# A graph layer and its feed-forward part on one core: the dense stage in another order of its engines, half of its weights loaded under the attention, the row tables made beside the first gathers

**Profiler page.** How to read it: one execution, slowest core, us unless ns; L and a number is a source line. 1 busy time by engine, 2 the same in 40 slices (tenths; PEclk the granted TensorE clock), 3 DMA queues, 4 the chain that set the end, 5 groups by cost and what they waited for, 6 DMA issues and landing times. The chain is left out here.

```text
span 3942.1 us, 71458 instructions
## 1 busy us (share of the span) xinstructions
PE 2884.9 (73%) x15113; PEld 2243.4 (57%) x15113; DVE 3198.6 (81%) x6531; ACT 2036.2 (52%) x8383; POOL 1887.4 (48%) x1919
## 2 busy tenths in 40 slices
PE   1464347777777777777777777777758888988887
PEld 1453335655555555555555556565546676767676
DVE  9999968998999999999999999999955656565554
ACT  2232236666666666666666666666632222222222
POOL 1000057777777777777777777777720000000000
PEclk9766669899999989998899998989968899989899
DMA  3211156666666666666666666666640000000000
GB/s 104 92 62 50 43 165 196 193 196 196 194 195 194 196 196 196 195 196 195 196 196 196 196 196 193 194 196 196 198 109 15 23 19 20 21 18 21 18 21 11
DMA packets 315324, 523.29 MB, mean 133 GB/s; under 512 B 97969, under 2 KB 192290, under 8 KB 314934
## 3 DMA queue, kind: packets, MB, share of 16 engines
q0 software_dynamic: 144800, 409.84, 36.1%
q1 hardware_dynamic: 170262, 111.13, 9.8%
HBM read 551.96 MB, written 33.57 MB: 149 GB/s over the span
## 5 line engine op out<-in xcount | busy, mean ns | idle before, releaser
L660 POOL DMA_INDIRECT big<-kv_rows,att_idx x1810 | 1818.2, 1005 | 988.6 <-issue 517.6
L789 PE MATMUL att_sums_ps<-att_onehot,att_ev 128*128 128x128 f32 x7240 | 1104.0, 305 | 0.5
L789 PEld LDWEIGHTS att_sums_ps<-att_onehot,att_ev 128*128 128x128 f32 x7240 | 966.7, 211 | 41.9 <-issue 11.7
L868 ACT ACTIVATE att_ev<-big,att_e_act 128x32 f32<-128x32 f32 x2896 | 653.3, 308 | 34.9 <-PE att_sums_ps L792 20.2
L734 DVE TENSOR_TENSOR att_prod<-big,att_q_ps 128x1280 f32<-128x1280 f32 x362 | 534.3, 1476 | 57.3 <-DMA big<-kv_rows,att_idx 42.0
L740 DVE TENSOR_REDUCE att_raw<-att_prod 128x40 f32<-128x1280 f32 x362 | 537.7, 1485 | 0.0
L1141 POOL TENSOR_TENSOR mlp_rstd<-mlp_var,mlp_minus_half 125x2 f32<-125x2 f32 x75 | 51.9, 692 | 947.7 <-DVE mlp_var L1179 947.7
L704 DVE TENSOR_TENSOR att_ev<-big,att_e_ps 128x512 f32<-128x512 f32 x724 | 488.1, 674 | 12.4 <-issue 11.1
L837 PE MATMUL att_max_ps<-ident,att_rowmax 128*16 128x128 f32 x362 | 107.0, 296 | 388.2 <-DVE att_rowmax L753 388.1
L837 PEld LDWEIGHTS att_max_ps<-ident,att_rowmax 128*16 128x16 f32 x362 | 33.8, 93 | 518.4 <-issue 494.9
L810 PE MATMUL att_q_ps<-att_q,att_hotT 128*128 128x256 f32 x724 | 287.4, 483 | 1.0 <-ACT att_hotT L877 1.0
(11 more groups left out here) (197 smaller groups left out, 4765.6 us busy)
## 6 DMA issues: line engine op xcount, KB each, us to landing
att_q<-q_rows SPq DMA_DIRECT2D x362, 128.0 KB, 3.4
big<-kv_rows,att_idx POOLq DMA_INDIRECT x1810
kv_rows<-order_qkv SPq DMA_DIRECT2D x48, 256.0 KB, 2.0
mlp_h<-h_rows SPq DMA_DIRECT2D x25, 250.0 KB
mlp_xr<-in_x_dram SPq DMA_DIRECT2D x25, 250.0 KB
out_dram<-mlp_res SPq DMA_DIRECT2D x25, 250.0 KB
big<-in_x_dram SPq DMA_DIRECT2D x6, 1024.0 KB
q_rows<-order_qkv SPq DMA_DIRECT2D x48, 128.0 KB, 1.7
```

The source lines that it names most:

```text
L660: pool.indirect_dma_start(out=kv[b][:, j, :], out_offset=None, in_=K.kv_dram, in_offset=bass.IndirectOffsetOnAxis(ap=idx[:, u, j:j + 1], a ...
L789: nc.tensor.matmul(att_ps[u % 2][:, k, :], ev[u % 2][:, j, k * P:(k + 1) * P], onehot[:, u, :], start=j == 0, stop=j == SL - 1)
L868: last = nc.scalar.activation(ev[u % 2][:, j, h * S.HD:(h + 1) * S.HD], kv[b][:, j, D + h * S.HD:D + (h + 1) * S.HD], ACT.Copy, scale=e_ac ...
```

**Starting point.**

- time, median of 3 runs (lowest to highest): 3950.26 us (3942.21 to 3953.42)
- the profiled execution: time, span: 3943.9 us, 3942.1 us
- busy over the span: PE, DVE, ACT, POOL: 73%, 81%, 52%, 48%
- granted clock of TensorE over the span: 0.88 of full speed
- order stage, up to the first load of an attention table: 0 to 513 us
- attention stage, up to the first load of a dense weight: 513 to 2912 us
- dense stage: 2912 to 3942 us

**Reference program.**

```python
def gnn(h, pairs):                       # h = layernorm(x), pairs = (src, dst)
    q, k, v = split((h @ W_qkv).reshape(nV, 8, 96), 3)
    scores = einsum('phi,phi->ph', q[src], k[dst]) / sqrt(32)
    m = segment_max(scores, src)
    e = exp(scores - m[src])
    att = segment_sum(e / segment_sum(e, src)[src] * v[dst], src)
    pre = layer_norm(att @ W_o + h, ln1_g, ln1_b)
    return layer_norm(gelu(pre @ W_i) @ W_out2 + pre, ln2_g, ln2_b)   # W_i: 256 x 1024

def ffn(x):                              # 4 experts, the best 2 of each node count
    shared = mlp(x, 256 -> 256 -> 128 -> 256)
    all_out = [mlp(x, 256 -> 128 -> 64 -> 256) for each expert]
    topv, topi = top_k(softmax(x @ gW + gb), 2)
    return shared + sum(all_out[topi] * softmax(topv))

x = x + gnn(layernorm(x), stack([src, dst], axis=1))
x = x + ffn(layernorm(x))
```

**Change tried.** In the dense stage DVE does `first_norm(g+1)` ahead of `second_norm(g)`. PE does `project(g+1)` between the wide layer (`pre @ W_i`) and the down layer (`@ W_out2`) of group g, issues its transposes apart from the work that reads them, and writes the output of the experts in another order; the wide layer waits for one result of group g - 2 instead of for both. ACT does the first exponential of the gates behind the four gelus. `W_o`, `W_i`, `W_out2` and the gains are loaded in the last two tiles of the attention, into memory that is free by then; the other weights are loaded behind the first rows of the dense stage and waited for in its step 1, and the bias is folded by POOL. The row tables are made at the start of the attention stage instead of the end of the order stage, and POOL's gathers wait for the slots alone. The rest of the file's functions keeps its form; names of buffers move to shared memory (`over_values`).

```diff
-        xs = [sb(f"x{b}", [P, L], F32) for b in range(2)]
+        xs = [K.wide[:, b * L:(b + 1) * L] for b in range(2)]
...
-            sp.wait_ge(row_nodes, 1)
-            table = K.node_table[1:1 + S.GROUPS * L].rearrange("(g r) -> g r", r=L)
-            for i in range(SL):
-                count = len(range(i, P, SL))
-                sp.dma_start(table[0:count, STARTS[i]:STARTS[i] + COUNTS[i]], row_f[i:P:SL, 0:COUNTS[i]])\
-                  .then_inc(nodes_out, 16)
-            sp.wait_ge(nodes_out, 16 * (SL + 1))
-            for c, (t0, rows) in enumerate(CHUNKS):
-                sp.dma_start(tile_rows[0:rows, c, :],
-                             bass.AP(K.node_table.tensor, t0 * P, [[P, rows], [1, P + 1]])).then_inc(rows_in, 16)
-            sp.wait_ge(flags, 1)
-            for c, (t0, rows) in enumerate(CHUNKS):
-                sp.dma_start(K.flag_table[t0 * P:(t0 + rows) * P].rearrange("(t p) -> t p", p=P), flag[0:rows, c, :])\
-                  .then_inc(flags_out, 16)
-            sp.dma_start(K.flag_table[S.ROWS:S.ROWS + 1].rearrange("(p c) -> p c", p=1),
-                         flag[0:1, 0, 0:1]).then_inc(flags_out, 16)
-            sp.wait_ge(flags_out, 16 * (len(CHUNKS) + 1))
...
+            def load_flags(i, u):
+                t = MB * i + u
                 sp.dma_start(flags[:, u, :],
                              K.flag_table[bass.ds(t * P, P + 1)].rearrange("(o c) -> o c", o=1).to_broadcast([H2, P + 1]))\
-                  .then_inc(tabled[u], 16)
+                  .then_inc(flags_in[u], 16)
+
+            def early_weights():
+                def load(into, source):
+                    sp.dma_start(into, source).then_inc(K.weights, 16)
+
+                load(K.w_o[:], A.w_o.rearrange("(k p) n -> p k n", p=P))
+                load(K.w_i[:], A.w_i.rearrange("(k p) n -> p k n", p=P))
+                load(K.w_2[:], A.w_out2.rearrange("(k p) n -> p k n", p=P))
+                for n, v in enumerate((A.ln1_g, A.ln1_b, A.ln2_g, A.ln2_b)):
+                    load(K.gains[:, n, :], v.rearrange("(o n) -> o n", o=1).to_broadcast([P, D]))
+
+            def row_tables():
+                sp.wait_ge(K.row_nodes, 1)
+                table = K.node_table[1:1 + S.GROUPS * S.L].rearrange("(g r) -> g r", r=S.L)
+                for n in range(SL):
+                    count = len(range(n, P, SL))
+                    sp.dma_start(table[0:count, S.STARTS[n]:S.STARTS[n] + S.COUNTS[n]],
+                                 K.row_f[n:P:SL, 0:S.COUNTS[n]]).then_inc(nodes_out, 16)
+                sp.wait_ge(nodes_out, 16 * SL)
+                for c, (t0, rows) in enumerate(CHUNKS):
+                    sp.dma_start(K.tile_rows[0:rows, c, :],
+                                 bass.AP(K.node_table.tensor, t0 * P, [[P, rows], [1, P + 1]])).then_inc(rows_in, 16)
+                sp.wait_ge(flagged, 2)
+                for c, (t0, rows) in enumerate(CHUNKS):
+                    sp.dma_start(K.flag_table[t0 * P:(t0 + rows) * P].rearrange("(t p) -> t p", p=P),
+                                 flag[0:rows, c, :]).then_inc(flags_out, 16)
+                sp.dma_start(K.flag_table[S.ROWS:S.ROWS + 1].rearrange("(p c) -> p c", p=1),
+                             flag[0:1, 0, 0:1]).then_inc(flags_out, 16)
+                sp.wait_ge(first_ok, 1)
+                window(0, 0)
+                window(0, 1)
+                sp.wait_ge(flags_out, 16 * (len(CHUNKS) + 1))
+
+            for u in range(NB):
+                tables(0, u)
+            row_tables()
+            for u in range(NB):
+                load_flags(0, u)
 
             def step(i, u):
-                tables(i, u)
-                if has(i, u, 2):
+                if has(i, u, NB):
+                    tables(i, u)
+                    load_flags(i, u)
+                if has(i, u, 4):
                     window(*before(i, u, 2))
+                if isinstance(i, int) and i == T // MB and u == 0:
+                    early_weights()
...
-                pool.wait_ge(tabled[u], 32 * (i + 1))
+                pool.wait_ge(tabled[u], 16 * (i + 1))
...
+            dve.wait_ge(rows_in, 16 * len(CHUNKS))
+            nc.vector.tensor_tensor(flag[:], K.tile_rows[:, :, 1:P + 1], K.tile_rows[:, :, 0:P], ALU.not_equal)\
+                .then_inc(flagged, 1)
+            dve.wait_ge(flagged, 1)
+            nc.vector.tensor_single_scalar(flag[:], flag[:], S.NEG, ALU.mult).then_inc(flagged, 1)
+            dve.wait_ge(nodes_turned, 1)
+            nc.vector.tensor_copy(node_f[:], node_ps).then_inc(nodes_ok, 1)
+            dve.wait_ge(nodes_ok, 1)
+            nc.vector.tensor_copy(K.first_i[:], node_f[0:1, :]).then_inc(first_ok, 1)
+            dve.wait_ge(firsts, 1)
+            nc.vector.tensor_tensor(K.local[:], node_f[:], first_ps, ALU.subtract).then_inc(locals_, 1)
+            dve.wait_ge(locals_, 1)
...
+            act.wait_ge(first_ok, 1)
...
+    def over_values(parts, *dims):
+
+        n = math.prod(dims)
+        flat = K.big[0:parts, used[0]:used[0] + n]
+        used[0] += n
+        assert used[0] <= S.NB * S.SL * 2 * S.D
+        if len(dims) == 2:
+            return flat.rearrange("p (a b) -> p a b", a=dims[0])
+        return flat.rearrange("p (a b c) -> p a b c", a=dims[0], b=dims[1])
+
     NE, E1, E2 = A.e_w1.shape[0], A.e_w1.shape[2], A.e_w2.shape[2]
...
+            fetch(0, 0, False)
             load(s_w1[:], A.s_w1.rearrange("(k p) n -> p k n", p=P))
             load(s_w2[:], A.s_w2.rearrange("(k p) n -> p k n", p=P))
             load(s_w3[:], A.s_w3)
...
-            for i, v in enumerate((A.ln1_g, A.ln1_b, A.ln2_g, A.ln2_b)):
-                load(gains[:, i, :], v.rearrange("(o n) -> o n", o=1).to_broadcast([P, D]))
...
-            fetch(0, 0, False)
             fetch(1, 1, False)
...
+                if more:
+                    power(first_power(g + 1))
                 if not is_int(g, GR):
-                    power(3 * g + 2)
-                    power(3 * g + 3)
-                if more:
-                    power(3 * g + 4)
+                    power(second_power(g))
+                    power(second_power(g) + 1)
+                if is_int(g, 0):
+                    pool.wait_ge(weights, WEIGHTS)
+                    pool.sem_inc(turns_pool, 1)
+                    pool.wait_ge(rstds, 4)
+                    bias3 = e_w3[E2:E2 + 1]
+                    nc.gpsimd.tensor_tensor(bias3, bias3, s_b3[E2:E2 + 1, :].unsqueeze(1).to_broadcast([1, NE, D]),
+                                            ALU.add).then_inc(folded, 1)
+                    pool.wait_ge(folded, 1)
...
-            dve.wait_ge(weights, WEIGHTS)
-            bias3 = e_w3[E2:E2 + 1]
-            nc.vector.tensor_tensor(bias3, bias3, s_b3[E2:E2 + 1, :].unsqueeze(1).to_broadcast([1, NE, D]),
-                                    ALU.add).then_inc(folded, 1)
+            dve.wait_ge(K.weights, S.WEIGHTS)
...
                 if back:
                     gates(g - 1, c)
+                if more:
+                    first_norm(g + 1, 1 - b, c)
                 if not is_int(g, GR):
                     second_norm(g, b, c)
-                if more:
-                    first_norm(g + 1, 1 - b, c)
                 if back:
                     gate_weights(g - 1, c)
                     finish(g - 1, 1 - b, c)
...
+            def turn_pre(g, b):
                 pe.wait_ge(pres, g + 1)
-                turn(pre[:, b], 2 * g + 1)
+                if not is_int(g, 0):
+                    pe.wait_ge(copied, 2 * g)
+                turn(pre[:, b])
+
+            def wide_layer(g):
+                pe.wait_ge(copied, 2 * g + 1)
                 at = mm_base(g, False)
                 if not (is_int(g, 0) or is_int(g, 1)):
-                    pe.wait_ge(results, NT * g - NT)
+                    pe.wait_ge(results, NT * g - 2 * NT + 1)
...
+                pe.wait_ge(acts, at + 5)
                 if not is_int(g, 0):
                     pe.wait_ge(results, NT * g)
+                shared_out(1)
+                expert_out(1, 0)
+                expert_out(1, 1)
+                pe.wait_ge(acts, at + 6)
                 if more:
                     pe.wait_ge(zs, g + 3)
                 elif is_int(g, GR - 2):
                     pe.wait_ge(zs, GR)
                 for j in range(NT):
-                    nc.tensor.matmul(ya_ps[:, j, :], a2[:, NE - 1, j * TN:(j + 1) * TN], e_w3[:, NE - 1, :],
-                                     start=True, stop=True)
-                for j in range(NT):
-                    nodes = slice(j * TN, (j + 1) * TN)
-                    one, two, _ = out_banks(j)
-                    nc.tensor.matmul(one[:, 0, :], h2[:, nodes], s_w3[:], start=True, stop=True)
-                    for o, e in ((one[:, 1, :], 0), (two[:, 0, :], 1), (two[:, 1, :], 2)):
-                        last = nc.tensor.matmul(o, a2[:, e, nodes], e_w3[:, e, :], start=True, stop=True)
-                        if e != 1:
```

(139 more changed lines are left out.)

69 lines of the change are left out of this document (17 added, 52 removed).

**Predicted.** No engine was full in the dense stage: PE and DVE waited for each other, and reordered, PE's own list would set the pace. Sum: 3950 - 128 - 25 - 4 + 2 = 3795 us, range 3770 to 3832 us.

**Outcome.** Run time went down by 5.3%.

| | before | after |
|---|---|---|
| time, median (lowest to highest) | 3949.15 us (3942.21 to 3953.42) | 3739.61 us (3733.74 to 3740.49) |
| profiled execution: time, span | 3943.9 us, 3942.1 us | 3738.99 us, 3737.2 us |
| ratio after / before, 95% interval | | 0.9468 (0.9451 to 0.9485) |
| PE busy, DVE busy | 73%, 81% | 76%, 86% |

A forecast was written before the change was run, and what follows sets the result against it.

The forecast's parts named there:

- The direction and the main place: Dense stage: PE and DVE wait for each other in turn; a new order lets PE's list set the pace; faster 0.96.
- The time of a group: Dense stage: PE's work a little under 33.20 us plus about 1 us of waits for ACT, 33.4 us a group.
- 128 us for the 22 groups: Dense stage: some 22 full steps, each 5.8 us shorter, remove 128 us.
- dips of the clock: Dense stage: PE's clock dips came in and behind waits that go away, so its work falls a little under 33.20 us.
- What closed DVE's wait: Dense stage: next group's first norm and projection moved ahead give DVE work in its 11.35 us gap before the down layer's end.
- a cost of 3 us on DVE: Dense stage: the exponential now behind the gelus adds some 3 us to DVE's loop of about 27.9 us.
- The start of the dense stage: First dense matmul, 27 us behind the first weight load, follows after about 2 us with weights already there: 25 us less.
- The start of the attention: Gathers start about 12 us sooner, but the first product still needs the row tables, which share the DMA queues: 4 us gained.
- a cost of the early loads: Attention, 2399 us, keeps its pace; early weights may cost its last tiles 1 to 3 us, entered as 2 us.

**Why the gain was right in kind and too small in size.**

**The direction and the main place: right.** The forecast was that TensorE (PE) and VectorE (DVE) wait for each other in every group of 250 nodes of the dense stage, that a new order of their steps closes the waits, and that PE then sets the pace. All three held. With the whole order put back, and all else of the change kept, the kernel took 3907.7 us instead of 3739.6 us. So 168 of the 209.5 us gained are the order of the dense steps. A group went from 39.08 us to 31.51 us. Over 22 groups that is 166.4 us, of which 98.5 us are PE's waits and 67.9 us are matmuls that take less time, at a mean granted clock of 0.99 instead of 0.92. The wide layer (`pre @ W_i`), 800 matmuls in both kernels, alone fell from 236.7 to 188.2 us.

**The time of a group: wrong, and this is the step that failed.** I took PE's work a little under the 33.20 us that I read from a group of the kernel before whose mean granted clock was 0.96, added 1 us of waits, and came to 33.4 us a group, so 32.4 us of work. Measured were 31.51 us a group over 22 groups: 31.2 us of work and 0.3 us of waits (30.9 us of work in a group at full clock). Of the 1.9 us, 1.2 us are the work and 0.7 us the waits. I forecast 128 us for the 22 groups and 166.4 us came, which is 38 of the 55 us by which the forecast missed. The mechanism was in the forecast, which expected dips of the clock to go with the waits. Its size was not: I took off 0.8 us where PE's busy time fell by 3.1 us a group, from an average of 34.3 us. PE's busy time of before was no fixed load, since it held matmuls at the lower clock. Two halves of wide layers in the kernel before, 16 matmuls each, show it:

```profile
3230.09 3.65 PE L1350 MATMUL mlp_mm_ps<-mlp_preT,mlp_w_i 128*128 128x250 f32 x16 [1.34 <-ACT mlp_inter L1452]
...
3261.96 5.11 PE L1350 MATMUL mlp_mm_ps<-mlp_preT,mlp_w_i 128*128 128x250 f32 x16 [1.44 <-DVE mlp_res L1265]
```

Both lie in the group of 33.20 us. With both halves at 3.65 us, that group holds 31.7 us of work; this estimate was within reach from the trace of the kernel before.

Every rearrangement that brought waits back brought longer matmuls with it, with the same number of them and the operands of the wide layer in the same memory. Per group (the last row is the kernel before, whose operands lay elsewhere):

| kernel | group, us | PE idle, us | PE busy, us |
|---|---|---|---|
| changed | 31.5 | 0.3 | 31.3 |
| norms and projection in the old order | 34.3 | 1.6 | 32.6 |
| exponential ahead of the gelus | 37.6 | 5.0 | 32.6 |
| transposes and outputs in the old order | 36.1 | 2.6 | 33.6 |
| old order, only the exponential behind the gelus | 37.5 | 3.25 | 34.25 |
| old order | 39.2 | 5.4 | 33.8 |
| kernel before | 39.1 | 4.8 | 34.3 |

The wide layer shows it directly: 7.02 us at a clock of 1.00 behind nearly unbroken work in the changed kernel, 9.69 us at a mean of 0.71 (1.2 and 2.4 GHz mixed) behind waits of 0.68 and 0.92 us once the transposes stand again directly ahead of their readers. The Trainium skill says in "TensorE: Matmul & The Clock Gate", section "A second HAM failure mode: psum-queue depth-cycling", that small, frequent pauses of PE between groups of matmuls make its clock go back and forth. The traces here agree as far as the averages go, with pauses of 0.68 and 0.92 us. A single pause does not decide it: with only the norms and the projection in the old order, two wide layers behind the same wait of 0.81 us took 9.90 us and 7.02 us. Nor does idle time alone fix the amount, as the table shows: the kernel with 5.0 us of idle, almost all in one piece, has less stretched work than the one with 2.6 us in small pieces.

**What closed DVE's wait: wrong in its weights.** I gave the credit to the swap that puts the next group's first norm and projection ahead of the second norm and the down layer, and I counted the exponential behind the gelus only as a cost of 3 us on DVE. The cost was there, 2.92 us in one group, but PE, which sets the pace, did not wait for it. With the swap alone undone the kernel took 3803.0 us, 63 us more. With the exponential alone put back it took 3879.7 us, 140 us more: ScalarE (ACT) stood 6.4 us at it, waiting for DVE, and held back the gelus, and PE was held 4.64 us in the middle of the wide layer. The kernel before has the same wait:

```profile
3227.93 0.21 ACT L1445 ACTIVATE mlp_g<-mlp_g 125x8 f32<-125x8 f32 x1 [5.38 <-DVE mlp_g L1228]
```

With the transposes and the outputs of the experts alone put back it took 3837.1 us, 97 us more; the forecast had no term for them. That the forecast came as near as it did owes something to luck: without the move that it counted only as a cost, the kernel is 66 us faster than the kernel before (3879.7 against 3945.6 us beside it).

**The parts do not add up, and the cause is therefore the three together.** Undone singly they cost 63, 140 and 97 us, 300 us in sum; undone together 168 us. The first and the third undone together cost 136 us, where their sum is 160 us. From the other side, the exponential moved alone in the old order gave 32 us. Each part left in the old way makes PE or DVE stand in each pass, and only with all three is PE busy from one group to the next.

**The start of the dense stage: right in size, half right in its reason.** I forecast 25 us; the gap from the last matmul of the attention to the first of the dense stage fell from 29.0 to 3.5 us. I put it down to weights that are there early. With the seven early loads (`W_o`, `W_i`, `W_out2` and four gains) moved back to the start of the stage the gap was 13.9 us, so 10.4 us are the early loads and about 15 us, by difference, the later wait for the other weights. The whole kernel lost 6 us by this by the medians and 12 us by the ratios to the kernel before. In the profiled execution its attention ended 4.8 us sooner, so the first dense matmul came 5.6 us later.

**The start of the attention: close.** I forecast 4 us, and the first product came 6.5 us sooner. The gathers started 15.7 us sooner, where I had said 12 us. The row tables came back 3.5 us later than before, at 511.7 us instead of 508.2 us, and the first product followed 8.4 us behind them instead of 18.4 us. The last thing that it waits for is PE's product of the q rows, not the gathers. The rest of the attention was 3.8 us shorter. I had allowed 2 us for a cost of the early loads in it. Among the six traced kernels with the same attention code its last matmuls started between 2896.3 and 2902.7 us, so no cost or gain of that size can be told there. Without the early loads they started at 2894.9 us, 1.4 us below the lowest of the six, which hints at a cost of the early loads but does not show one. Whether the shared queues delayed the row tables was not tried apart.

**What to carry to other kernels.**

Read an engine's floor from a stretch in which it worked without a pause at full clock, not from its busy time beside its own waits: here that time was 30.9 us, where the busy time of the better group before was 33.20 us. Where no whole stretch is free of pauses, compare equal pieces of work: half a wide layer took 3.65 us or 5.11 us. On an engine that works in program order, a small instruction that waits for a late partner holds back all that stands behind it; the exponential of 0.21 us was worth 140 us among the other changes, and 32 us without them. In a loop that two engines share, judge a new order as a whole, since each part alone may only turn one wait into another.

**What the runs showed of the hardware that was not expected.**

With waits of under 1 us alone the lower clock comes into most of the work behind them: 0.68 and 0.92 us around the transposes, then a wide layer of 9.69 us instead of 7.02 us. It is not fixed from one wait to the next. With the transposes and outputs in the old order eleven of eleven wide layers were long (8.45 to 10.05 us); with the norms and the projection in the old order, and 0.4 to 0.9 us of wait ahead of each, nine of twelve were (8.39 to 10.07 us), and three took 7.02 us. And in the changed kernel, where PE is idle only 0.3 us a group, the clock still falls in five of 22 groups, at the start of the wide layer. The windows of one such layer, in the same columns:

```profile
3171.00:3178.00 7.00, 6.87 (x40) 5.68 (x38) 5.09 (x15) 1.69 (x4) 0.69 (x1) 1.00 0.20 71
3178.00:3181.00 3.00, 3.00 (x9) 2.54 (x10) 2.93 (x4) 1.02 (x2) 0.00 (x0) 0.63 0.11 30
3181.00:3184.00 3.00, 3.00 (x12) 2.57 (x12) 2.78 (x5) 1.17 (x2) 0.00 (x0) 0.80 0.18 56
```

PE had been busy 6.87 of the 7 us before, with the last outputs, transposes, sums and logits, all short. The layer took 8.71 us. These dips come 126.3 us apart, every fourth group (3051.68, 3177.99, 3304.30, 3430.60, 3556.91 us), and cost 1.7 us each. Why in this group and not in the next three is left open.

In the changed kernel a change of ACT's table cost the 1.28 us of the load and nothing more: the gelu ends at 3218.49 us, the load runs from 3218.50 us, and the exponential starts at 3219.80 us. The Trainium skill gives, in "ScalarE: Activation LUTs", section "What ACT_TABLE_LOAD costs", about 1283 ns for the load, with which the trace agrees, and about 1380 ns of drain beside it, which this trace does not have in that place; the measurement decides.
